# Tail gates in two PSUM banks, layer norms in two parts, and window places read ahead, in a four-layer graph network

### Which function is being tuned?

```python
def _layernorm(x, axis=-1, eps=1e-05):
    m = jnp.mean(x, axis=axis, keepdims=True)
    v = jnp.var(x, axis=axis, keepdims=True)
    return (x - m) / jnp.sqrt(v + eps)

def _L0_gnn_ref(x, edge_index, ...):
    att = jax.nn.sigmoid(xs @ W_att[:d] + xd @ W_att[d:] + b_att)     # xs = x[src], xd = x[dst]
    messages = (xs @ W_msg + b_msg) * att
    aggregated = jax.ops.segment_sum(messages, dst, num_segments=num_nodes)
    ...                                                               # GRU cell, batch norm

def sage_conv(h, Wl, b, Wr):                                          # three times in layer 2
    agg = jax.ops.segment_sum(h[src], dst, num_segments=n) * inv_deg
    return agg @ Wl + b + h @ Wr
...
x = _layernorm(x + _L0_gnn_ref(x, ...))
x = _layernorm(x + _L1_gnn_ref(x, ...))                               # three transformer convolutions
x = _layernorm(x + _L2_gnn_ref(x, ...))
x = _layernorm(x + _L3_gnn_ref(x, ...))                               # ends with two products per 448 nodes
return x
```

### Which lines change?

Three edits. (1) All gates of layer 0 go through PSUM banks 2 and 3 in turn, one block at a time, in the tail too; the sums of the tail's quads go to banks 0 and 1. The quads' own sigmoids come after the second block of a step. (2) The norms after layers 0, 1 and 3 are done in two parts, groups 0 to 6 and 7 to 12: the first part's moments and factors come among the second part's statistics, and its rows are normalized between them. In the last norm a group is transposed as soon as the products are two chunks past it. (3) In the mean-aggregation layers the places of a quad's single columns are read before the sums of the quad are waited for.

```diff
@@ the norm: DVE (ACT likewise: root(0) after group 6, the first part's odd blocks between the later copies)
+        NORM_PARTS = (range(0, 7), range(7, GROUPS))
+        FACTORS_AT = NORM_PARTS[0][-1] + 1
+        def first_part_share(g, parity):
+            blocks = range(parity, part_blocks(0)[1], 2)
+            share = -(-len(blocks) // (GROUPS - FACTORS_AT - 2))
+            n = g - FACTORS_AT - 1
+            return blocks[n * share:(n + 1) * share] if n >= 0 else ()
...
+            for g in NORM_PARTS[0]:
+                moments_of(g)
+            variances(0)
+            for g in NORM_PARTS[1]:
+                moments_of(g)
+                if g == FACTORS_AT:
+                    factors(0)
+                    dve.wait_ge(ln_shift.sem, ln_shift.at(1))
+                for b in first_part_share(g, 0):
+                    norm(b)
+            variances(1)
+            factors(1)
+            for b in range(part_blocks(1)[0], BLOCKS, 2):
+                norm(b)
@@ the gates of layer 0, ACT
-        GATE_BANKS = QUADS
+        GATE_BANKS, LAST_BANKS = (2, 3), (0, 1)
...
-                    if n >= max(TAIL, 2):
-                        act.wait_ge(adj_used.sem, adj_used.at(n - 1))
...
-                    for j in range(nb):
-                        ins = act.activation(masked_part[n % 2][:, j * width:(j + 1) * width], dst_b, ACT.Sigmoid, bias=table_rows[:, b0 + j, D:ROW])
-                    ins.then_inc(chunk_gate.sem, 1)
+                    for j in range(nb):
+                        m = GATES_TO[n] + j
+                        if m >= 2:
+                            act.wait_ge(gate_read.sem, gate_read.at(m - 1))
+                        act.activation(bank[GATE_BANKS[m % 2]][:, 0:width], dst_b, ACT.Sigmoid, bias=table_rows[:, b0 + j, D:ROW]).then_inc(chunk_gate.sem, 1)
+                        if j == min(1, nb - 1):
+                            for q in quads:
+                                if q + 2 < RUN_QUADS:
+                                    gates(q + 2)
@@ the products with the adjacency, DVE
-                    dve.wait_ge(chunk_gate.sem, chunk_gate.at(GATES_TO[TAIL] + n - TAIL + 1))
-                    dve.tensor_tensor(part, part, adj_chunk[n % ADJ_IN][:, 0:nb * width], ALU.mult).then_inc(masked.sem, 1)
+                    if n >= 2:
+                        dve.wait_ge(adj_used.sem, adj_used.at(n - 1))
+                    for j in range(nb):
+                        m = GATES_TO[n] + j
+                        dve.wait_ge(chunk_gate.sem, chunk_gate.at(m + 1))
+                        dve.tensor_tensor(part[:, j * width:(j + 1) * width], bank[GATE_BANKS[m % 2]][:, 0:width],
+                                          adj_chunk[n % ADJ_IN][:, j * width:(j + 1) * width], ALU.mult).then_inc(gate_read.sem, 1)
@@ the sums of the gathered quads, PE
-                    pe.wait_ge(c_added.sem, c_added.at((q + 1 - QUADS) * QUAD))
+                    pe.wait_ge(c_added.sem, c_added.at((q + 1 - (QUADS if q < FIRST_QUADS else len(LAST_BANKS))) * QUAD))
@@ the mean-aggregation layers, DVE
                 windows = window_at(DVE, DENSE + q * QUAD, QUAD)
+                columns = [c for d in range(extras_by(q), extras_by(q + 1), QUAD) for c in window_at(DVE, d, QUAD)]
                 dve.wait_ge(c_rows.sem, c_rows.at(q + 1))
...
-                if q >= EARLY_QUADS and extras_left[0]:
-                    add_extras(min(EXTRAS_A_QUAD, extras_left[0]))
+                if columns:
+                    add_extras(extras_by(q), columns)
@@ the last stage, PE
+        def rows_by(c):
+            if c + 1 >= CHUNKS:
+                return GROUPS
+            return len([g for g in range(GROUPS) if chunk_of(sum(blocks_of(g)) - 1) <= c - 2])
...
                 for c in range(CHUNKS):
...
+                    pe.matmul(o, wout[0], aggT[:, cut(c)], start=True, stop=False)
+                    pe.matmul(o, wout[1], spare[:, cut(c)], start=False, stop=True).then_inc(filled.sem, 1)
+                    for g in range(rows_by(c - 1), rows_by(c)):
+                        pe_bank_free(rows_at[g])
+                        pe.wait_ge(emptied_dve.sem, emptied_dve.at(chunk_of(sum(blocks_of(g)) - 1) + 1))
+                        pe_transpose_group(g, lambda b: aggT[:, b * P:(b + 1) * P], rows_at[g] % BANKS)
-                pe_norm(aggT, AT_NORM, lambda g, b: pe.wait_ge(emptied_dve.sem, ...), 0)
```

More of the change, by code:

```diff
@@ L418, in pe_norm, with part_blocks @@
                 pe_transpose_group(g, lambda b: yT[:, b * P:(b + 1) * P], (first + g) % BANKS)
-        def dve_norm(dstN, first, act_before, steps_before):
+        NORM_PARTS = (range(0, 7), range(7, GROUPS))
+        FACTORS_AT = NORM_PARTS[0][-1] + 1
+        def part_blocks(k):
+            return NORM_PARTS[k][0] * QUAD, sum(blocks_of(NORM_PARTS[k][-1]))
+        def first_part_share(g, parity):
[3 more added lines that the diff above has]
+            return blocks[n * share:(n + 1) * share] if n >= 0 else ()
@@ L421, in dve_norm, with moments_of @@
+        def dve_norm(dstN, places, act_before, steps_before, ahead=lambda g: None):
             mean, var, shift = moments[:, :, 0], moments[:, :, 1], stats[:, :, 0]
-            for g in range(GROUPS):
+            def moments_of(g):
                 b0, nb = blocks_of(g)
-                dve.wait_ge(filled.sem, filled.at(first + g + 1))
+                ahead(g)
+                dve.wait_ge(filled.sem, filled.at(places[g] + 1))
                 for j in range(nb):
-                    ins = dve.bn_stats(stats[:, b0 + j, :], bank[(first + g) % BANKS][:, j * P:(j + 1) * P])
+                    ins = dve.bn_stats(stats[:, b0 + j, :], bank[places[g] % BANKS][:, j * P:(j + 1) * P])
@@ L427, in dve_norm @@
                 ins.then_inc(ln_stats.sem, 1)
[L428 to L439, removed]
-                dve.tensor_scalar(dstN[:, b, :], dstN[:, b, :], mean[:, b:b + 1], var[:, b:b + 1], ALU.subtract, ALU.mult).then_inc(norm_dve.sem, 1)
-        def act_norm(dstN, first):
-            var, shift = moments[:, :, 1], stats[:, :, 0]
+            def variances(k):
+                lo, hi = part_blocks(k)
+                dve.wait_ge(ln_stats.sem, ln_stats.at(NORM_PARTS[k][-1] + 1))
+                for b in range(lo, hi):
+                    ins = dve.bn_aggr(moments[:, b, :], stats[:, b, :])
+                ins.then_inc(step.sem, 1)
+                dve.wait_ge(step.sem, step.at(steps_before + 2 * k + 1))
+                dve.tensor_scalar(var[:, lo:hi], var[:, lo:hi], EPS, None, ALU.add).then_inc(ln_var.sem, 1)
@@ new lines, in factors, with norm @@
+            def factors(k):
+                lo, hi = part_blocks(k)
+                dve.wait_ge(ln_root.sem, ln_root.at(k + 1))
+                dve.reciprocal(var[:, lo:hi], var[:, lo:hi]).then_inc(step.sem, 1)
+                dve.wait_ge(step.sem, step.at(steps_before + 2 * k + 2))
+                dve.scalar_tensor_tensor(shift[:, lo:hi], mean[:, lo:hi], -1.0, var[:, lo:hi], ALU.mult, ALU.mult).then_inc(ln_shift.sem, 1)
+            def norm(b):
+                dve.wait_ge(emptied_act.sem, emptied_act.at(act_before + b // QUAD + 1))
+                dve.tensor_scalar(dstN[:, b, :], dstN[:, b, :], mean[:, b:b + 1], var[:, b:b + 1], ALU.subtract, ALU.mult).then_inc(norm_dve.sem, 1)
@@ L444, in act_norm, with root, norm @@
+        def act_norm(dstN, places):
+            var, shift = moments[:, :, 1], stats[:, :, 0]
+            def root(k):
+                lo, hi = part_blocks(k)
+                act.wait_ge(ln_var.sem, ln_var.at(k + 1))
+                act.activation(var[:, lo:hi], var[:, lo:hi], ACT.Sqrt).then_inc(ln_root.sem, 1)
+            def norm(b):
+                act.activation(dstN[:, b, :], dstN[:, b, :], ACT.Identity, bias=shift[:, b:b + 1], scale=var[:, b:b + 1]).then_inc(norm_act.sem, 1)
             for g in range(GROUPS):
@@ L446, in act_norm @@
                 act.wait_ge(ln_stats.sem, ln_stats.at(g + 1))
[L447 to L452, removed]
+                act.copy(dstN[:, b0:b0 + nb, :].rearrange("p b d -> p (b d)"), bank[places[g] % BANKS][:, 0:nb * P]).then_inc(emptied_act.sem, 1)
+                if g == NORM_PARTS[0][-1]:
+                    root(0)
+                if g == FACTORS_AT + 1:
+                    act.wait_ge(ln_shift.sem, ln_shift.at(1))
+                for b in first_part_share(g, 1):
+                    norm(b)
+            root(1)
+            act.wait_ge(ln_shift.sem, ln_shift.at(2))
+            for b in range(part_blocks(1)[0] + 1, BLOCKS, 2):
+                norm(b)
         def sp_norm(dst, srcN):
@@ L461, in sp_norm, with norm_passed @@
             sp.wait_ge(rows_stored.sem, rows_stored.at(16 * X_PARTS))
-        def norm_passed():
-            for c, n in ((ln_stats, GROUPS), (ln_var, 1), (ln_root, 1), (ln_shift, 1), (norm_act, BLOCKS // 2), (norm_dve, BLOCKS - BLOCKS // 2)):
+        def norm_passed(parts=len(NORM_PARTS)):
```

(89 more changed lines are left out.)

### What does the profiler show before the change?

One profiled execution on the slowest core, in us unless ns is written; L12 is line 12 of the kernel. 1 busy time (PEld: TensorE's weight loads), 2 busy tenths in 40 slices (PEclk: granted clock), 3 DMA queues, 4 the chain that ended last, 5 costly groups with the idle time before them and its releaser, 6 DMA issues. The chain is left out here.

```text
span 7304.5 us, 119699 instructions
## 1 busy us (share of the span) xinstructions
PE 5532.3 (76%) x30113; PEld 4188.3 (57%) x30113; DVE 4765.3 (65%) x20815; ACT 2110.6 (29%) x5508; POOL 4989.9 (68%) x5173
## 2 busy tenths in 40 slices
PE   4674758776777767777777767789898997889897
PEld 3442434555666556666656656666665665667675
DVE  7984647466666556666736666664545556888887
ACT  1043532211111411111321111243333433545544
POOL 5777775577777477777477777647476573777774
PEclk6677878788888878888878888899999997988888
DMA  9432341577776567777557777657566663222222
GB/s 304 134 85 71 95 93 49 149 207 208 210 210 205 152 189 208 208 207 208 165 169 210 208 209 208 184 171 209 159 209 183 203 207 84 57 56 56 56 57 53
DMA packets 911599, 1151.23 MB, mean 158 GB/s; under 512 B 143137, under 2 KB 676193, under 8 KB 911009
## 3 DMA queue, kind: packets, MB, share of 16 engines
q1 hardware_dynamic: 689200, 673.54, 30.6%
q0 software_dynamic: 202464, 461.07, 23.5%
q10 hardware_dynamic: 19346, 9.66, 0.5%
HBM read 882.09 MB, written 261.74 MB: 157 GB/s over the span
## 5 line engine op out<-in xcount | busy, mean ns | idle before, releaser
L487 POOL DMA_INDIRECT G<-table_kv,idx x2496 | 2379.9, 953 | 944.7 <-issue 744.5
L1595 DVE SCALAR_TENSOR_TENSOR sums<-ramp,place,bank 128x128 f32<-128x128 f32 x2496 | 718.7, 343 | 1201.4 <-PE bank L1542 1078.7
L1533 PE MATMUL bank<-ident,G 128*128 128x128 f32 x2496 | 645.4, 336 | 731.1 <-DMA G<-table_kv,idx 723.2
L1980 POOL DMA_INDIRECT G<-table_h,src_idx x864 | 824.1, 954 | 483.9 <-issue 257.8
L1514 ACT COPY slab<-bank 128x512 f32<-128x512 f32 x624 | 365.4, 586 | 2494.5 <-PE bank L1533 2494.5
L487 POOL DMA_INDIRECT G<-table_h,idx x832 | 827.7, 995 | 302.1 <-issue 233.4
L1542 PE MATMUL bank<-qT,slab 128*128 x4992 | 920.1, 342 | 102.8 <-issue 85.9
L1533 PEld LDWEIGHTS bank<-ident,G 128*128 128x128 f32 x2496 | 385.4, 165 | 947.1 <-DMA G<-table_kv,idx 894.6
L1542 PEld LDWEIGHTS bank<-qT,slab 128*128 128x128 f32 x4992 | 807.2, 245 | 202.3 <-issue 201.5
L534 PE MATMUL bank<-OH,sums 128*128 128x128 f32 x4992 | 855.0, 327 | 75.8 <-DVE sums L523 37.5
L534 PEld LDWEIGHTS bank<-OH,sums 128*128 128x128 f32 x4992 | 769.8, 235 | 112.6 <-DVE OH L514 95.8
(11 more groups left out here) (348 smaller groups left out, 8820.1 us busy)
## 6 DMA issues: line engine op xcount, KB each, us to landing
stash<-G SPq DMA_DIRECT2D x312, 512.0 KB
sums<-stash SPq DMA_DIRECT2D x624, 256.0 KB
sums<-adjacency SPq DMA_DIRECT2D x294, 522.5 KB
adjacency<-same SPq DMA_DIRECT2D x49, 1184.0 KB, 14.5
same<-adjacency SPq DMA_DIRECT2D x90, 522.5 KB
G<-table_kv,idx POOLq DMA_INDIRECT x2496
sums<-adjacency SPq DMA_DIRECT2D x48, 408.0 KB
table_kv<-G SPq DMA_DIRECT2D x72, 256.0 KB, 2.9
```

The lines of the kernel that those rows point to most:

```text
L487: pool.indirect_dma_start(G[:, s, 0:width], None, tab, bass.IndirectOffsetOnAxis(ap=idx[:, s:s + 1], axis=0)).then_inc(c_gather[s].sem, 16)
L1533: ins = pe.transpose(bank[q % 2][:, (s % QUAD) * P:(s % QUAD + 1) * P], G[:, s, 0:D], ident[:])
L1595: ins = dve.scalar_tensor_tensor(scratch[:, s % QUAD, :], ramp[:], place[:, bass.ds(t * SLOTS + s, 1)], bank[2 + q % 2][:, (s % QUAD) * P: ...
L1980: pool.indirect_dma_start(G[:, s, 0:D], None, table[l], bass.IndirectOffsetOnAxis(ap=src_idx[:, DENSE + t:DENSE + t + 1], axis=0)).then_in ...
```

### How fast was the old version?

| what | value |
|---|---|
| time, median of 3 runs (lowest to highest) | 7299.74 us (7294.67 to 7299.81) |
| profiled execution's own time, its span | 7306.32 us, 7304.5 us |
| busy: PE, DVE, ACT, POOL | 5532.3, 4765.3, 2110.6, 4989.9 us |
| L1118 DVE, product of one block's gates before the tail, 128x418 | 248 + 242 times, 570 ns |
| L941 ACT, one block's gates before the tail, 128x418 | 441 times, 597 ns |
| L882 POOL, scatters into the adjacency | 544 times, 526.9 us busy, 165.5 us of issue |
| L2033 DVE, adds of single columns in layer 2 | 1632 times, 163 ns |

### What was predicted before the run?

GpSimd, almost full, was taken to bound the tail, and TensorE (159.10 of 160 us busy) the mean-aggregation layers. Gains of 12 us (tail), 10, 2 and 4 (norms) and 0 sum to 28 us: 7272 us, within 7254 to 7287.

### Faster or slower?

Change in run time: -0.22%.

The changed kernel took 7281.0 us (median of 10 runs, 7269.17 to 7288.64) against 7295.88 us before on the same chips: a ratio of 0.9978 with a 95% interval of 0.997 to 0.9986, faster by about 16 us. That it is faster is clear; that it is faster by over 0.2% is not, since the interval reaches to both sides of 0.998. The profiled execution took 7273.61 us with a span of 7271.8 us. Single executions of either kernel lie up to 20 us apart, so the pair of traces (32.7 us apart) gives the parts and the medians give the whole. Stages that the change does not touch moved too: between the first and the second layer norm the gap between the traces grew by some 5 us.

A forecast was written before the change was run, and what follows sets the result against it.

The forecast's parts named there:

- 12 from the tail: Tail of the first graph layer: VectorE alone would gain some 30 us, but almost full GpSimd becomes the bound, so 12 us.
- 16 from the norms: Norms in two parts: 10 us gained in the last norm, 2 and 4 us in those after layers one and two.
- nothing from the mean-aggregation layers: Mean-aggregation layers: TensorE is busy 159.10 of 160 us; reading places earlier shortens VectorE's waits off the path: 0.
- the range: Whole kernel: the time was expected within 7254 to 7287 us, around 7272 us.
- the step that failed: Mean-aggregation layers: from TensorE's 159.10 of 160 us busy to VectorE's waits lying off the path, worth 0.
- The cap: Tail: GpSimd, with 104.7 us of gathers, 21.9 of issue and only 14.9 of waiting, limits the gain to 12 us.
- 10 us in the last norm: Last norm: from 24.5 us after the products, about 14.6 are left, 10 us gained; 2.6 us of statistics follow the products.
- The first norm: Norm after layer one: no products to hide in, a gain of 2 us.
- the second: Norm after layer two: no products to hide in, a gain of 4 us because its stores start earlier.
- The strongest way to slower: 490 gates ahead of the tail, four banks to two: 0.1 us more each is 49 us, 7321 us; slower 0.04.

### Why was the prediction right in the whole and wrong in its parts?

The forecast was 28 us faster (12 from the tail, 16 from the norms, nothing from the mean-aggregation layers); 7281.0 us were measured, about 16 us faster. That the time lies in the range is luck: the tail gave some 15 us more than its term, the norms some 6 to 11 us less, and the mean-aggregation layers took 16 to 20 us where the sum had 0.

**The main cause of the outcome is a gain of about 27 us in the tail, some 5 to 10 us in the norms, and a loss of 16 to 20 us in the mean-aggregation layers that reading the places ahead brought.** With the tail's gates and banks alone the kernel took 0.9963 of the time before. With the places read as before and the rest kept, the kernel took 0.9956 of the time before; with the whole change 0.9978.

**The mean-aggregation layers: the step that failed.** The prediction took TensorE, shown busy for 159.10 of 160 us, for what paces these layers, and VectorE's reads for work off the path, worth 0. It also held that earlier reads shorten VectorE's waits; they lengthened its loop from 4.94 to 5.07 us. VectorE paces these layers. With one read more in a quad, its loop went from 5.07 to 5.44 us, the kernel became about 74 us slower by the ratios, and TensorE did 847 matmuls in 160 us at the place in the layer where it had done 950. With the reads put back where they were and the rest of the change kept, the three layers took 1260.0 us, against 1278.7 with the change and 1258.8 before.

TensorE was not idle beside it. In that stretch of the kernel before, its bf16 products start 0.18 us one after the other, and its pauses beyond the usual spacing of its matmuls add up to 53 us of the 1172 us from first to last adjacency product of the three layers (69 of 1188 us after the change, 137 of 1256 us with one read more). So the reading of TensorE as nearly full was right. What failed is the step from there to slack on VectorE: its loop had no slack either, and it ended last. In the first of the three layers its last column add ended 17 us after TensorE's last product with the adjacency in the kernel before, and 19 us after it with the change. From a layer's first sum to its last column add VectorE took 7.2, 6.4 and 6.3 us longer, together the 19.9 us by which the layers grew. In the third layer of the kernel before, TensorE's last product with the adjacency starts at 6069.5 us and VectorE's last column add at 6088.8 us (the numbers behind "to"):

```profile
L1966 PE MATMUL bank<-sums,same x1764: 277/340/555, 4811.5 to 6069.5; 128*128 128x418 bf16 x163, 128*128 128x272 bf16 x33
...
L2033 DVE TENSOR_TENSOR sums<-sums,rows x1632: 158/160/233, 4866.9 to 6088.8; 128x1 f32 x182
```

The Trainium skill, in "Perfetto Trace Analysis", section "Identifying the Most-Contended Engine", says that matmul busy time is a poor measure of how close a kernel is to its limit. Here it did not mislead about TensorE: it fell with the matmuls done, from 159.10 to 155.82 us after the change and to 140.63 us with the fourth read. What could have been seen before is that VectorE's timeline closes on itself: 1.55, 0.52, 1.03, 0.35, 1.03 and 0.45 us make up the 4.94 us of a quad, and in none of the gaps of the quads shown did it wait for another engine.

**Why reading ahead makes it slower.** Each add waits for the semaphore of the one before it: between column adds it is 0.29 us from start to start, of which 0.16 is the add. A read of four places takes 0.34 us on VectorE's own queue. Between the fourth and the fifth column add it does not wait for the add ahead of it: in the kernel before it starts 0.03 us after that add has started, and runs while the next add waits for the semaphore. Between the last sum and the first column add it starts only 0.04 us after the sum's end. The starts in the two traces, in us, medians of the quads, for the three transitions of a quad:

```
                                  before                    after
last column -> first sum     0.608  (one read)        1.353  (three reads)
last sum -> first column     0.813  (one read)        0.420  (none)
fourth -> fifth column       0.511  (one read)        0.291  (none)
sum                          1.932                    2.064
```

Reads in a row cost 0.37 us each after the first, and that is more than the two moved reads had cost in their places (0.39 and 0.22 us). The 0.13 us more per quad, in 68 quads of three layers, would be some 27 us; the stage grew by 19.9, and a quad by 0.09 us on the mean, since some quads took longer than 4.94 us before too. The reads were to fill the wait for TensorE's sums, but there was little of it: 42.2 us in the three layers, 27 of them ahead of a layer's first column add.

**The tail: right mechanism, mis-sized term.** The prediction said that VectorE's 49.6 us of waiting for a whole step of gates would mostly go, and held the gain to 12 us because GpSimd was nearly full. With the gates and banks alone the gain was 27 us. The cap was read from gathers of 1246 ns, and that duration was itself a product of the old tail: of the tail's 112 gathers, 20 overlapped the 2.0 us product of two SBUF operands by more than 0.2 us and took 2.20 us on the mean; the 90 that met none of it took 0.96. The change cut the products to half a microsecond and the gathers to 956 ns, so the cap rose with the bound. That the wait and not the gathers held the tail is shown by the kernel in which only the long product was split: gathers of 1018 ns, the same 49.5 us of waiting for ScalarE, and a tail 4.1 us longer than before. That the short turns and not the PSUM took the wait away is shown by the kernel with the tail's gates in SBUF and all else as changed: its tail took 174.9 us. How much the new place of the quads' sigmoids adds is not shown.

**The norms: right direction, less than forecast.** Of the 10 us in the last norm the last stage shows 7.2 (52.5 to 45.3). The products end 5.0 us later in their stage (28.0 against 23.0), as forecast, but the statistics end 6.8 us after them and not 2.6, since VectorE does the sums, the statistics and the first part's rows one after the other there. The first norm gave 1.1 us and not 2, the second 1.1 us and not 4; why so little is open.

**The strongest way to slower**, the gates ahead of the tail through two banks, did not come: the scatters ended at 980.3 us before and at 977.8 after, so two banks cost nothing there, which fits the prediction's view that the scatters pace that stretch.

### What carries over to other kernels?

An engine that is full does not give the others slack: look for each engine whose timeline closes on itself, work and own gaps, and for the one that ends last. Compare windows of two traces at the same place of a stage, since the count of matmuls in 160 us changes along a layer. A read of registers between two dependent instructions can be partly hidden by the first one's semaphore; three such reads in one place cost 0.13 us more per quad here than apart. And a cap that is read from durations before holds only if the change does not touch what stretches them.

### What did the runs show of the hardware?

An indirect gather of GpSimd that lies across VectorE's long product of two SBUF operands grows by about as long as the two overlap: 1.39 us with 0.58 us of overlap, and up to 3.06 us with 2.24, across a product of 2.34 us. Products of 0.5 us with both operands in SBUF left the mean at 981 ns with two gate buffers in turn, and at 1018 ns where five or six products came in a row; the 27 gathers that lay across the latter took 1.15 us on the mean and 1.34 at most. The Trainium skill, in "SBUF — State Buffer", section "SBUF: two separate sides", says that a VectorE instruction with two SBUF inputs and a GpSimd instruction that reads SBUF exclude each other for a whole instruction. The long product agrees with it, 2.20 against 0.96 us, and the short ones do not speak against it: no gather grew by more than 0.4 us, less than one such product lasts.

A VectorE read of four places into registers took 0.34 us and cost 0.37 us when nothing was there to hide it (1.19 to 1.56 us of gap with a fourth read).
